# First feed-forward product of samples two to eight: seven products of block sums per two tiles in place of two tiles of four products each

**Trace summary.** One profiled execution on the slowest core, in us unless ns is written; L12 is line 12 of the kernel. 1 busy time (PEld: TensorE's weight loads), 2 busy tenths in 40 slices (PEclk: granted clock), 3 DMA queues, 4 the chain that ended last, 5 costly groups with the idle time before them and its releaser, 6 DMA issues.

```text
span 1838.2 us, 25547 instructions
## 1 busy us (share of the span) xinstructions
PE 1747.1 (95%) x9128; PEld 1367.0 (74%) x9128; DVE 1002.4 (55%) x2361; ACT 878.8 (48%) x1992; POOL 311.2 (17%) x380
## 2 busy tenths in 40 slices
PE   5899988999999999999999989999999999999997
PEld 3688776677777767676777668888888888888886
DVE  5899766665666566565665754533333333333322
ACT  4788646666666666666666653312121212121210
POOL 6788420101020200101020000101010101010101
PEclk8999999999999999999999889999999999999999
DMA  6122144333343433343324612010101010101000
GB/s 270 69 92 92 70 149 109 75 92 88 87 116 92 109 70 104 75 127 81 80 71 116 205 59 81 1 69 0 69 1 69 1 69 1 69 1 69 0 24 23
DMA packets 43317, 139.87 MB, mean 76 GB/s; under 512 B 7956, under 2 KB 8212, under 8 KB 34104
## 3 DMA queue, kind: packets, MB, share of 16 engines
q1 hardware_dynamic: 43192, 138.23, 25.0%
HBM read 54.32 MB, written 33.55 MB: 48 GB/s over the span
## 4 chain that ended last, share of the span: by engine, by line
PE 85%; DVE 6%; ACT 6%; issue 2%; POOL 1%; DMA 0%; POOLq 0%; ACTq 0%; DVEq 0%
PE psum L83 22%; PE psum L85 21%; PE psum L84 21%; PE psum L1605 6%; PE psum L1588 4%; PE psum L1620 3%; PE psum L1513 2%; ACT k_turned L1342 1%; ACT k_rows L1336 1%; PE psum L1630 1%; DVE k_samples L1152 1%; ACT k_samples L1351 1%; DVE psum L1144 1%; PE psum L1531 1%; PE psum L1539 1%
## 5 line engine op out<-in xcount | busy, mean ns | idle before, releaser
L1144 DVE CUSTOM_DVE_ANT_0 psum<-psum,b_mask 128x512 f32<-128x512 f32 (+3 forms) x512 | 247.3, 506 | 204.0 <-PE psum L1588 201.9
L1336 ACT ACTIVATE k_rows<-psum,b_mx 128x512 f32<-128x512 f32 (+3 forms) x512 | 267.9, 531 | 122.0 <-DVE b_mx L1144 121.4
L2092 ACT ACTIVATE k_act<-psum,k_smalls 128x512 f32<-128x512 f32 x128 | 88.1, 688 | 443.5 <-PE psum L85 442.2
L1989 DVE CAST k_act_hi<-k_act 128x512 fp32r<-128x512 f32 x128 | 56.6, 442 | 333.8 <-ACT k_act L2092 333.8
L1605 PE MATMUL psum<-k_ident,k_rows 128*128 128x128 f32 x1280 | 199.7, 280 | 4.6 <-DVE k_turned L1196 2.9
L85 PE MATMUL psum<-k_normed,k_weights 128*128 128x512 f32 x512 | 203.8, 398 | 0.0
L1588 PE MATMUL psum<-k_stack 96*128 96x512 f32 (+3 forms) x512 | 154.8, 347 | 24.7 <-ACT k_rows L1336 21.6
L1605 PEld LDWEIGHTS psum<-k_ident,k_rows 128*128 128x128 f32 x1280 | 154.7, 144 | 29.6 <-issue 12.2
L83 PE MATMUL psum<-k_act_hi,k_w_hi 128*128 128x512 f32 x384 | 150.6, 392 | 0.0
L85 PE MATMUL psum<-k_act_hi,k_w_lo 128*128 128x512 f32 x384 | 150.5, 392 | 0.0
L84 PE MATMUL psum<-k_act_lo,k_w_hi 128*128 128x512 f32 x384 | 150.0, 391 | 0.0
(11 more groups left out here) (302 smaller groups left out, 3778.3 us busy)
## 6 DMA issues: line engine op xcount, KB each, us to landing
k_stack<-k_samples SPq DMA_DIRECT2D x384, 128.0 KB, 2.4
x<-k_tokens SPq DMA_DIRECT2D x10, 1024.0 KB, 4.3
k_tokens<-x SPq DMA_DIRECT2D x8, 1024.0 KB, 5.4
d<-k_result SPq DMA_DIRECT2D x32, 256.0 KB, 2.3
k_raw<-x SPq DMA_DIRECT2D x8, 1024.0 KB, 4.8
k_raw<-d SPq DMA_DIRECT2D x8, 1024.0 KB, 6.9
out<-k_result SPq DMA_DIRECT2D x8, 1024.0 KB, 3.9
k_samples<-in_x SPq DMA_DIRECT2D x4, 1024.0 KB, 12.0
```

The costliest lines, as they stand in the source:

```text
L1144: last = dve.tensor_tensor_reduce(got, got, mask[:, S - width:S], -INV_SQRT_DH, -2.0 * MASKED, ALU.add, ALU.min, mx[n % 2][:, h, t:t + 1])
L1336: act.activation(rows[:, h, ROWS_AT[t]:ROWS_AT[t] + width], sc(n, u)[:, at:at + width], ACT.Exp, bias=mx[n % 2][:, h, t:t + 1], scale=-1.0 ...
L1989: dve.tensor_copy(act_hi[k][:], act_f[:]).then_inc(act_hi_set, 1)
L2092: act.activation(act_f[:], hidden(n), ACT.Gelu, bias=small(smalls, "b1", n % M)).then_inc(gelu_set, 1)
```

**Old kernel.**

- median of three executions: 1841.43 us (1839.22 to 1842.59)
- profiled execution, its own time: 1839.99 us
- its span: 1838.2 us
- TensorE busy: 1747.1 us, 95% of the span
- VectorE, ScalarE, GpSimd busy: 1002.4, 878.8, 311.2 us
- share of TensorE in the chain of waits: 85%
- Gelu of a tile on ScalarE (L2092): 688 ns
- high part and low part of a tile on VectorE (L1989, L1991): 442 ns, 690 ns
- bias on GpSimd, 128x512 (L1931): 1600 ns
- load of a sample of 1 MB (k_raw<-x, k_raw<-d) to landing: 4.8 us, 6.9 us
- store of a result of 1 MB to landing: 3.9 us

**Computes.**

```python
h2 = layernorm(x1, gamma2, beta2)                      # 512 tokens x 512 channels
ff = jax.nn.gelu(h2 @ W1 + b1, approximate=False) @ W2 + b2   # W1: 512 x 2048, W2: 2048 x 512
x2 = x1 + ff
g = gate_score[:, None, None]
return x + g * (x2 - x)
```

**Modification.** The first sample keeps its plain product. For samples two to eight, two hidden tiles and the two halves of the 512 tokens make a 2 x 2 block, the contraction of 512 channels is halved too, and the Winograd form of Strassen's scheme is used. W1's block sums are made once on the chip during the first samples, split into high and low parts, written to a DRAM buffer (7 factors x 4 blocks of 128, 1.8 MB for a pair of tiles) and read back for each pair and sample into a ring of three places. The block sums of the activations are made per sample. Each of the seven products is 6 matmuls of 256 columns, in half a PSUM bank. Five additions on VectorE and one copy on ScalarE join them into two tiles. The high part of the Gelu result moves from VectorE to ScalarE, the addition of GpSimd from the end of a sample to its start, and the output goes out in four stores of 256 KB.

```diff
+PRODUCTS = {1: (A11, X11), 6: (S2, T2), 7: (S3, T3), 4: (A22, T4), 5: (S1, T1), 2: (A12, X21), 3: (S4, X22)}
+RING = 3
...
+        def factors_in(n):
+
+            if n < RING:
+                sp.wait_ge(hidden_full, M)
+            else:
+                sp.wait_ge(product_full, FACTORS * (n - RING + 1))
+            if n - RING in IN_PLACE:
+                wait_stored(sp, n - RING)
+            wait_stored(sp, n % HALF)
+            sp.dma_start(as_stored(ring[n % RING]), io["w1_factors"][n % HALF]).then_inc(factor_ld[n % RING], 16)
...
+        def sample_out(b):
+            for j in range(J):
+                sp.wait_ge(gated, J * b + j + 1)
+                sp.dma_start(sample_at(io["out"], b)[:, j, :], base[:, j, :]).then_inc(out_st, 16)
...
     def gpsimd(pool):
         for b in range(B):
+            for j in range(J):
+                pool.wait_ge(base_set, J * b + j + 1)
+                pool.tensor_scalar(base[:, j, :], base[:, j, :], pb[:, b, GB2 + j:GB2 + j + 1], None, ALU.add).then_inc(biased, 1)
...
-            for j in range(J):
-                pool.wait_ge(gated, J * b + j + 1)
-                pool.tensor_scalar(base[:, j, :], base[:, j, :], pb[:, b, GB2 + j:GB2 + j + 1], None, ALU.add).then_inc(out_set, 1)
...
+        def block_sums(b):
+
+            x11, x12, x21, x22 = (quadrant(k, t) for k, t in ((0, 0), (0, 1), (1, 0), (1, 1)))
+            dve.wait_ge(h_set, J * b)
+            dve.wait_ge(h_lo_set, FACTORS * (b - 1) + 3)
+            dve.tensor_tensor(x11, x12, x11, ALU.subtract).then_inc(sum_set, 1)
...
+        def partial_of(pair, n):
...
+            k = (6, 7, 5, 5, 3)[n]
+            dve.wait_ge(product_full, FACTORS * pair + PRODUCT_AT[k] + 1)
+            halves = whole_tile.rearrange("p (h s) -> p h s", h=2)
+            out, got, other = ((u2, product_out(6), beside_first[:, 0, :]), (u3, product_out(7), u2),
+                               (beside_first[:, 1, :], product_out(5), u2),
+                               (halves, product_bank(5), u3.unsqueeze(1).to_broadcast([P, 2, S // 2])),
+                               (halves, product_bank(3), beside_first))[n]
+            dve.tensor_tensor(out, got, other, ALU.add).then_inc(partial_set, 1)
...
+        def product(pair, k):
+
+            b, (a, i), w = 1 + pair // HALF, PRODUCTS[k], ring[pair % RING]
+            if k == 1:
+                if pair in IN_PLACE:
+                    pe.wait_ge(factor_lo, len(parts) * (MADE_AT[pair] + 1))
+                else:
+                    pe.wait_ge(factor_ld[pair % RING], 16 * loads_of(pair))
+            if k in (1, 7):
+                if pair:
+                    pe.wait_ge(partial_set, PARTIALS * pair - int(k == 1))
+                else:
+                    pe.wait_ge(gelu_set, M - int(k == 1))
+            if k in (4, 2):
+                pe.wait_ge(partial_set, PARTIALS * pair + (1 if k == 4 else 2))
+            if pair % HALF == 0:
+                pe.wait_ge(h_lo_set, FACTORS * (b - 1) + SPLIT_AT[i] + 1)
+            x_hi, x_lo = by_half_tokens(unit(b, i, 0)), by_half_tokens(unit(b, i, 1))
+            three_pass(pe, product_out(k), [(w[:, a, 0, c, :], w[:, a, 1, c, :], x_hi[:, c, :], x_lo[:, c, :])
+                                            for c in range(2)]).then_inc(product_full, 1)
...
+        def period(b, p):
+
+            more = b and b + 1 < B
+            n, at = HALF * (b - 1) + p + 1, M * b + 2 * p
+            m = (2 * p, 2 * p + 1) if b == 0 else (2 * p + 1, 2 * p)
+            first = n < HALF * (B - 1)
+            if first:
+                product(n, 1)
+                product(n, 6)
+            second_product(at, m[0], 0, 1)
+            if first:
+                product(n, 7)
+            second_product(at, m[0], 2, 3)
...
+            if first:
+                product(n, 4)
+                product(n, 5)
+            second_product(at + 1, m[1], 0, 1)
+            if first:
+                product(n, 2)
+                product(n, 3)
+            second_product(at + 1, m[1], 2, 3)
```

More of the change, by code:

```diff
@@ L1828, in attention_engines, with loads_of @@
             "contexts_out": wait_contexts_out, "results": wait_results, "results_taken": wait_results_taken, "first": wait_first,
[L1829 to L1837, removed]
+            "projected": wait_projected, "mask": mask, "split": wait_split, "stacked": wait_stacked, "st": st, "mv": mv, "var": var, "rstd": rstd}
+HALF = M // 2
+FACTORS = 7
+A11, A12, A22, S4, S1, S2, S3 = range(FACTORS)
+X11, T1, T2, T3, T4, X22, X21 = range(FACTORS)
+PRODUCTS = {1: (A11, X11), 6: (S2, T2), 7: (S3, T3), 4: (A22, T4), 5: (S1, T1), 2: (A12, X21), 3: (S4, X22)}
+PRODUCT_AT = {k: n for n, k in enumerate(PRODUCTS)}
+PARTIALS = 5
+SPLIT_ORDER = (X11, X22, X21, T1, T3, T2, T4)
+SPLIT_AT = {i: n for n, i in enumerate(SPLIT_ORDER)}
+RING = 3
+START, MID, TOKENS, NORMALISE, BACK = 4, 6, (7, 7, 8, 8), 9, (10, 10, 11, 11)
+MADE = (2, 3, 0, 1, 4, 5, 6, 7)
+MADE_AT = {pair: n for n, pair in enumerate(MADE)}
+STEP_PARTS = {4: (2, 0), 5: (2, 1), 6: (3, 0), 7: (3, 1), 8: (0, 0), 9: (0, 1), 11: (1, 0), 12: (1, 1)}
+EARLY_PARTS = {-1: (4, 0), 0: (4, 1), 2: (5, 1), 4: (6, 1), 5: (7, 0)}
+LATE_PARTS = {1: (5, 0), 3: (6, 0), 5: (7, 1)}
+IN_PLACE = (0, 1, 6, 7)
+LOADED = [n for n in range(HALF * (B - 1)) if n not in IN_PLACE]
+def loads_of(n):
+    return sum(k % RING == n % RING for k in LOADED if k <= n)
 QUARTER = M // J
@@ L1908, in samples @@
             sp.dma_start(w2_raw[3], io["w2"][:, 3 * QUARTER:4 * QUARTER, :]).then_inc(w2_ld[3], 16)
[L1909 to L1918, removed]
+            pair_in(2)
+            sample_in(1)
+            for n in range(J):
+                pair_in(MADE[n + 1])
+                factors_out(MADE[n])
+            factors_in(2)
+            factors_in(3)
+            pair_in(5)
+            factors_out(4)
+            sample_out(0)
+            factors_in(4)
+            sample_in(2)
+            pair_in(6)
+            factors_out(5)
+            factors_in(5)
+            pair_in(7)
+            factors_out(6)
+            factors_in(HALF)
+            factors_out(7)
+            for n in range(HALF + 1, HALF * (B - 1)):
+                b, p = divmod(n - RING, HALF)
+                if b and p == 0:
+                    sample_out(b)
+                factors_in(n)
+                if b and p == 1 and b + 2 < B:
+                    sample_in(b + 2)
+            sample_out(B - 1)
+            sp.wait_ge(out_st, 16 * J * B)
         return after, samples
@@ L1942, in weights_low @@
         def weights_low(m):
-            if m % 2 and (m + 3) // 2 < M // 2:
+            if m % 2 and (m + 3) // 2 < HALF:
                 w1_low((m + 3) // 2)
@@ L1947, in weights_low, with factor_low, factor_sums, factors_low @@
                 w2_low(m + 2)
-        def add_attention(b, j):
+        def factor_low(pair, n):
+            dve.wait_ge(factor_hi, len(parts) * MADE_AT[pair] + n + 1)
+            at, to = parts[n][3], made_in[pair]
+            dve.tensor_tensor(to[:, at, 1, :, :], made_of(parts[n]), to[:, at, 0, :, :].bitcast(F32),
+                              ALU.subtract).then_inc(factor_lo, 1)
+        def factor_sums(pair):
+            a11, a21, a12, a22 = (given[k][:, :, a, :] for k, a in ((0, 0), (0, 1), (1, 0), (1, 1)))
+            at = 4 * MADE_AT[pair]
+            dve.wait_ge(factor_lo, len(parts) * MADE_AT[pair] + 2)
+            dve.tensor_tensor(a22, a21, a22, ALU.add).then_inc(factor_sum, 1)
+            dve.wait_ge(factor_sum, at + 1)
+            dve.tensor_tensor(a21, a11, a21, ALU.subtract).then_inc(factor_sum, 1)
+            dve.wait_ge(factor_sum, at + 2)
+            dve.tensor_tensor(a11, a22, a11, ALU.subtract).then_inc(factor_sum, 1)
+            dve.wait_ge(factor_sum, at + 3)
+            dve.tensor_tensor(a12, a12, a11, ALU.subtract).then_inc(factor_sum, 1)
+        def factors_low(pair, stage):
+            if stage == 0:
+                factor_low(pair, 0)
+                factor_low(pair, 1)
+                factor_sums(pair)
+            else:
+                factor_low(pair, 2)
+                factor_low(pair, 3)
+        def add_attention(b):
             dve.wait_ge(x_ld, 32 * b)
-            dve.tensor_tensor(x[:, j, :], x[:, j, :], d[:, j, :], ALU.add).then_inc(mid_set, 1)
-        def start_result(b, j):
+            for j in range(J):
+                dve.tensor_tensor(x[:, j, :], x[:, j, :], d[:, j, :], ALU.add).then_inc(mid_set, 1)
+        def start_result(b):
             if b == 0:
@@ L1998, in step @@
[L1998 to L2004, removed]
-                for j in range(J):
[L2006 to L2013, removed]
-                normalise(b + 1)
[L2015 to L2020, removed]
+            dve.tensor_tensor(act_lo[k], act_f[:], act_hi[k].bitcast(F32), ALU.subtract).then_inc(act_lo_set, 1)
@@ new lines, in pair_low @@
+        def pair_low(pair, second):
+            n = M + 2 * pair + (0 if second else 1)
+            dve.wait_ge(added, n - 1)
```

(221 more changed lines are left out.)

206 lines of the change are left out of this document (135 added, 71 removed).

**After the run.** Run time went down by 1.8%.

The kernel after took 1808.9 us (median of four executions, 1805.53 to 1811.81) beside 1841.72 us for the kernel before (four executions, 1839.22 to 1842.59): a ratio of 0.9823, 95% interval 0.9800 to 0.9847. The profiled execution took 1811.81 us, with a span of 1810.0 us and a granted clock of 0.976 on average.

What follows compares the result with a forecast made beforehand. TensorE was taken to bound the stage; 1841.4 us less 29 for narrower, fewer matmuls, less 6 at the end, plus 5 for stalls gave 1811 us, range 1792 to 1845, with chance 0.79 for faster.

Steps and rivals of the forecast that it cites:

- The engine that bounds the stage: Feed-forward stage: TensorE busy for a whole middle window at full clock, VectorE working 13.7 and ScalarE 10.0 of 40 us.
- The price of a matmul of 256 columns: First product of samples two to eight: 0.12 us each, 42 taking 5.04 us against 5.56, saving 29 us over 56 pairs.
- The rival: First product: 256-column matmuls cannot hide weight loads, cost 0.14 us, lose 18 us; about 1858 us; chance of slower 0.17.
- The end: Kernel's end, TensorE idle 11 of 48 us: GpSimd's addition moved ahead of the sum and store cut in four save 6 us.
- The added work: Per pair: some 4 us VectorE, 3 us ScalarE in a 10.6 us period; factor loads about 8.5 us; off TensorE.
- Stalls: Where block sums and splits crowd two periods of a sample, and where the factors are made: 5 us lost.

**Why the prediction was right.**

The main cause of the measured outcome: TensorE sets the time of the feed-forward stage, and the change takes one eighth of the columns off the first product of seven samples, in matmuls that cost half as much as they are half as wide. A middle sample takes 87.4 us instead of 92.2, 0.60 us less for each of 56 pairs, 33 us in all. When an eighth product was put back in each pair and all else left, a middle sample took 93.1 us and the kernel 1843.7 us, more than the 1841.5 us measured beside it for the kernel before. The whole machinery of block sums, factor loads and additions around the seven products brings nothing by itself: the kernel with eight products takes about 10 us more than the kernel before with only the shorter end (1834.0 us). The product that is left out brings all of the gain in the stage.

Step by step:

- **The engine that bounds the stage** was said to be TensorE, from a window in which it had no gap. Right: it has none after the change either, with VectorE at 23 and ScalarE at 17 of 40 us.
- **The price of a matmul of 256 columns** was said to decide, and put at 0.12 us from one place in the attention stage, called the only one there; that trace has 80 matmuls of 256 columns whose next start is 0.12 us later, nearly all with a transpose next, so the figure stood on firmer ground than was said. The saving was put at 0.52 us a pair and 29 us in all; it came to 0.60 and 33 us. The term that was mis-sized is this price: 0.12 us was read to two digits, and it is 0.1183 us where no group of transposes stands in front. 42 of them are 4.97 us (5.04 had been said), the 24 matmuls of 512 columns that they replace 5.56 us at 0.2318 us (5.56 had been said), and the difference is 0.59 us of the 0.60.
- **The rival**, that a weight load of 0.19 us could not hide behind so narrow a matmul and each would take 0.14 us, fell: with starts 0.12 us apart a load of 0.19 us overlaps what runs before it. The Trainium skill, page "TensorE: Matmul & The Clock Gate", section "Step-by-step: what each phase is for", says that the next weights are loaded while the running matmul goes on; the trace agrees, since each matmul of 256 columns has a load of 0.19 us and the starts are closer than that.
- **The end** was put at 6 us, for GpSimd's addition taken out of it and smaller stores. Somewhat mis-sized: that part of the change alone, put into the kernel before, gave 7.5 us (1833.97 beside 1841.46; interval 5.0 to 10.9 us), and in its trace the stretch from the last start of a matmul to the end fell by 7.7 us (11.8 to 4.1). What had not been counted is that the first three sums are now read while TensorE still works on the last ones: three of VectorE's four readings start before the last matmul does. How much of the 7.7 us that is was not measured apart.
- **The added work** was put at some 4 us of VectorE and 3 us of ScalarE per pair, and a load of factors at 8.5 us. VectorE's and ScalarE's busy time rose by 132 and 126 us in all, 2.4 and 2.2 us a pair (net of what left them), and a load took 7.4 to 7.8 us. As had been said, none of it holds TensorE in the middle samples: with every load cut to one seventh a middle sample stayed at 87.4 us.
- **Stalls** were put at 5 us, around the block sums of each sample and where the factors (the block sums of W1) are made. The block sums cost nothing in the middle samples. The making of the factors cost more than that: the second sample took 95.8 us in the profiled execution, 8.4 us over a middle one. TensorE waits five times there, 5.8 us of idle time or 6.6 us by its starts, the longest 2.84 us for a load that could only be issued when the store of the same factors had landed, and 1.7 us is a fall of the clock behind it. With making cut to one sixteenth for four pairs, loads to one seventh, or both, the sample took 90.9, 90.8 and 88.9 us, and the kernel 1805.5, 1806.5 and 1801.0 us.
- **What had been left out**: 4.1 us of the profiled execution's loss lie before the stage, in code that the change does not touch, so they say nothing of it (below).

The time of 1808.9 us is so near to the 1811 us of the sum in part by luck, because its terms erred both ways: 33 us gained for 29, 7.5 for 6, and some 8 us lost in the profiled execution for 5, besides the 4 us that came from elsewhere. For the profiled executions 1840.0 - 33.4 - 7.5 + 8.4 + 4.1 gives 1811.6 us, and 1811.8 were measured. The span's own balance is -28.2 us: +4.1 before the stage, +2.5 and -8.3 in the first and last sample, +3.3 in the second, -23.9 in five middle ones, -5.9 behind the last sample's reading of the sums.

**What to carry to other kernels.**

When one engine has no idle time and the others are half idle, a scheme that trades its work for more of theirs can pay by the matmuls that it drops (here 33 us, less some 8 us in its first round), provided that smaller matmuls keep their price per column: look for a narrow matmul anywhere in the trace, since its distance to the next start decided this case. Look at the first round of such a scheme by itself, where operands are made, stored and read back in one queue: there the lead that later rounds have is not yet built up. And the end of a kernel is worth a look of its own: an addition that does not need the sum can go before it, and partial results can be read while the last ones are still being computed.

**What was not expected of the hardware.**

The attention stage, whose instructions are the same in both kernels, ended 4.1 us later in the profiled execution after the change (5.8 us later at 1034 us; from there to the first split tile the kernel before lost 1.7 us more than the other). The delay arises in steps, where the granted clock of a window differs. Windows of the kernel after, and then of the kernel before:

```profile
500.00:600.00 100.00, 95.64 (x592) 72.36 (x591) 61.45 (x178) 65.16 (x178) 10.52 (x13) 0.97 0.38 96
```

```profile
500.00:600.00 100.00, 95.64 (x604) 72.19 (x603) 62.65 (x183) 66.15 (x183) 11.14 (x14) 1.00 0.38 96
```

The same work gets 0.97 of the clock in one execution and 1.00 in the other, in this window and in that from 900 to 1000 us; what makes the difference is not shown. The first split tile began at 1087.5 us before, and at 1091.6, 1090.3, 1088.2, 1087.2 and 1087.9 us in the five profiled kernels with block products: this stage alone moves single executions by some 4 us, and a term of that size is safely read from stretches inside the trace, not from totals.

Halving the width of a matmul kept the price per column to within 4% (0.1193 us for 256, 0.2302 us for 512 in the middle samples after the change), but the starts of the float32 transposes of 128 columns are 0.109 us apart. That is well above half of 0.1193: whether float32r products of 128 columns would also cost so much was not tried, and would have to be measured before blocks are cut in half once more.
